# Layer 2's attention along sequences: scores and weights one group ahead, z two groups ahead, the reset gate in the values' banks

## The chip, the cores and the metric

One core of one Trainium2 chip runs the whole kernel, a decoder of four layers in one launch. The metric is the device time of one execution in microseconds; the time before is the median of three runs, 2582.14 us (2580.97 to 2588.17). A profile was taken of one more execution.

## The reference, cut to what matters

Each layer has a self-attention, a cross-attention and a feed-forward block with routed experts, on x of 64 sequences of 64 positions and 128 features (4096 columns of 128 on the chip). The change touches the last part of layer 2's self-attention:

```python
xn = layernorm(x) * ln_w + ln_b
v  = silu(xn @ Wv.T + bv)                      # 256 wide
mx = ema(xn)
base = mx @ Wmx.T + bmx                        # u 128, z 128, r 256, hx 128
u, z, r, hx = sigmoid(base_u), silu(base_z), silu(base_r), base_hx
q, k = z * qk_gamma[0] + qk_beta[0], z * qk_gamma[1] + qk_beta[1]
attn = laplace(q @ k.T / L + bias)             # 0.5 * (1 + erf(...))
h = attn @ v
h = silu(hx + (h * r) @ Wh.T + bh)
x = x + residual + u * (h - residual)
```

The weights are formed as gelu(t)/t of a shifted and scaled score t, since gelu(t)/t is half of 1 + erf(t/sqrt 2); u is formed with tanh, since sigmoid(a) is 0.5 + 0.5 tanh(a/2).

## The kernel before, in words

`l2_attn` first normalises twice and averages along time; the change leaves these alone. Its last stage walks over 8 groups g of 512 columns, that is of 8 sequences. No order is planned at run time: each engine has its own program, written out by hand, a loop over groups 0 to 6 and a last group apart (`turns`), and the engines meet through semaphores alone. All queues are in order.

For one group TensorE does, in this order: the scores (L1882, 8 small products into bank 6), the values of the next group (L1857 the bias, L1859 the products, banks 0 and 1), the projection hx (L1887, bank 7), h = weights times values (L1893, 8 products into banks 2 and 3), u and z of the next group (L1866, banks 4 and 5), the two products with Wh added onto bank 7 (L1899, L1900) and the two halves of the next group's reset gate r (L1870, banks 2 and 3 again). Each operand is float32, so that one product is two instructions in the trace.

ScalarE does gelu (L1933), silu of the values (L1910), tanh for u (L1916), silu of z (L1918), silu of bank 7 (L1941, into `l2a_h_new`), silu of the two halves of r (L1923). Gelu lies in another activation table than the rest, so there are two table loads a group.

VectorE does four operations that turn scores into t and 1/t (L1963, L1967, L1969, L1971), the weights (L1976, two halves), the update gate 0.5 + 0.5 tanh (L1978), h times r out of banks 2 and 3 (L1980), the next group's queries and keys from z (L1952), and the update of x in four operations on `l2a_h_new` (L1987 subtract, L1989 times gate, L1991 add, L1993 add into x).

GpSimd copies the normalised columns of the next group for the values' products (L1849); before the loop it also makes the bias rows (L1837 to L1844) that the first values' product waits for.

Before the loop come u, z and r of group 0, the queries and keys of group 0, and the values of group 0. Buffers are single: one `l2a_qk`, one `l2a_values`, one `l2a_weights`, one `l2a_r`, one `l2a_h_new`.

Of the kernel before, what the change touches and what calls it, by code (L numbers as in the profile page):

```python
# [95 lines left out]
def count(n):  # L96

    return n + 1
# [1608 lines left out]
def l2_attn(k, toeplitz):  # L1707
# [3 lines left out]
    nc = k.nc  # L1711
    SIGMA, MU = 0.282095, 0.707107
    with ExitStack() as outer:
        hs = outer.enter_context(nc.sbuf_tensor("l2a_h", [D, T], F32))
        xn = outer.enter_context(nc.sbuf_tensor("l2a_xn", [D, T], F32))
        mx = k.h
# [86 lines left out]
        with Stage(nc) as st:  # L1803
            (zeroed, bias_step, bias_cast, staged, v_mm, v_sb, uz_mm, r_mm, uz_sb, r_sb, qk_ready, s_mm, shifted, at_zero, t_ready, inverted,
             g_ready, a_ready, gate_ready, h_mm, r_ready, o_mm, o_sb, less, gated, summed) = st.sem(*["l2a_" + n for n in (
                 "zeroed@pool bias_step@pool bias_cast@pool staged@pool v_mm@pe v_sb@act uz_mm@pe r_mm@pe uz_sb@act r_sb@act qk_ready@dve s_mm@pe shifted@dve at_zero@dve t_ready@dve inverted@dve g_ready@act "
                 "a_ready@dve gate_ready@dve h_mm@pe r_ready@dve o_mm@pe o_sb@act less@dve gated@dve summed@dve").split()])
# [5 lines left out]
            uz = st.sb("l2a_u_z", [D, 2, GW])  # L1813
            rg = st.sb("l2a_r", [D, 2, GW])
            ug = st.sb("l2a_update_gate", [D, GW])
# [9 lines left out]
            def turns(eng, step):  # L1825

                with eng.Fori(0, G - 1) as g:
                    step(g, False)
                step(G - 1, True)

            with st.block() as block:
# [19 lines left out]
                @block.tensor  # L1851
                def _(pe):
                    def values(g):
                        pe.wait_ge(staged, count(g + 1))
                        pe.wait_ge(v_sb, count(g))
# [7 lines left out]
                    def update_and_z(g):  # L1863
                        pe.wait_ge(uz_sb, count(2 * g))
                        for i in range(2):
                            nc.tensor.matmul(k.bank(4 + i), k.w(f"l2a_wmx{i}"), of_group(mx, g)).then_inc(uz_mm, 1)  # L1866

                    def reset(g):
                        for i in range(2):
                            nc.tensor.matmul(k.bank(2 + i), k.w(f"l2a_wmx{2 + i}"), of_group(mx, g)).then_inc(r_mm, 1)  # L1870

                    update_and_z(0)
                    reset(0)
                    pe.wait_ge(bias_cast, count(1))
                    values(0)

                    def step(g, last):
                        pe.wait_ge(qk_ready, count(g + 1))
                        for t in range(TPG):
                            for b in range(2):  # L1880
                                c = slice(t * 128 + b * 64, t * 128 + b * 64 + 64)
                                m = nc.tensor.matmul(k.bank(6)[b * 64:b * 64 + 64, t * S:t * S + S], qk[:, 1, c], qk[:, 0, c])  # L1882
                        m.then_inc(s_mm, 1)
                        if not last:
                            values(g + 1)
                        pe.wait_ge(o_sb, count(g))
                        nc.tensor.matmul(k.bank(7), k.w("l2a_wmx4"), of_group(mx, g), start=True, stop=False)  # L1887
# [19 lines left out]
                def _(act):  # L1907
                    def values(g):
                        act.wait_ge(v_mm, count(g + 1))
# [3 lines left out]
                    def update_and_z(g):  # L1913

                        act.wait_ge(uz_mm, count(2 * g + 1))
                        nc.scalar.activation(uz[:, 0], k.bank(4), ACT.Tanh, bias=hb[:, 1:2], scale=0.5).then_inc(uz_sb, 1)  # L1916
                        act.wait_ge(uz_mm, count(2 * g + 2))
                        nc.scalar.activation(uz[:, 1], k.bank(5), ACT.Silu, bias=k.w("l2a_bmx1")).then_inc(uz_sb, 1)  # L1918

                    def reset(g):  # L1920
                        for i in range(2):
                            act.wait_ge(r_mm, count(2 * g + (i + 1)))
                            nc.scalar.activation(rg[:, i], k.bank(2 + i), ACT.Silu, bias=k.w(f"l2a_bmx{2 + i}"))\  # L1923
                                .then_inc(r_sb, 1)

                    nc.scalar.preload_act_table(ACT.Silu)
                    update_and_z(0)
                    reset(0)
                    values(0)

                    def step(g, last):
                        act.wait_ge(t_ready, count(g + 1))
                        nc.scalar.activation(tt[:, 2], tt[:, 0], ACT.Gelu).then_inc(g_ready, 1)  # L1933
                        act.wait_ge(h_mm, count(g + 1))
                        if not last:
                            values(g + 1)
                            act.wait_ge(gate_ready, count(g + 1))
                            update_and_z(g + 1)
                        act.wait_ge(summed, count(g))
                        act.wait_ge(o_mm, count(g + 1))  # L1940
                        nc.scalar.activation(hh[:, :], k.bank(7), ACT.Silu, bias=hb[:, 0:1]).then_inc(o_sb, 1)  # L1941
                        if not last:
                            reset(g + 1)
# [4 lines left out]
                def _(dve):  # L1948
                    def queries_keys(g):
                        dve.wait_ge(uz_sb, count(2 * g + 2))  # L1950
# [5 lines left out]
                    queries_keys(0)  # L1956
                    t0, eq, ge = (tt[:, i] for i in range(3))
                    dve.wait_ge(zeroed, count(1))

                    def step(g, last):  # L1960

# [9 lines left out]
                        nc.vector.reciprocal(eq, t0).then_inc(inverted, 1)  # L1971
                        dve.wait_ge(inverted, count(g + 1))
                        dve.wait_ge(g_ready, count(g + 1))
                        for b in range(2):
# [3 lines left out]
                        nc.vector.tensor_scalar(ug[:, :], uz[:, 0], 0.5, 0.5, ALU.mult, ALU.add).then_inc(gate_ready, 1)  # L1978
                        dve.wait_ge(h_mm, count(g + 1))
                        nc.vector.tensor_tensor(rg[:, :, :], k.ps[:, 2 * 512:4 * 512].rearrange("p (c n) -> p c n", c=2),  # L1980
                                                rg[:, :, :], ALU.mult).then_inc(r_ready, 1)
                        if not last:
                            queries_keys(g + 1)

                        dve.wait_ge(gate_ready, count(g + 1))
# [3 lines left out]
                        nc.vector.tensor_tensor(hh[:, :], hh[:, :], ug[:, :], ALU.mult).then_inc(gated, 1)  # L1989
                        dve.wait_ge(gated, count(g + 1))  # L1990
                        nc.vector.tensor_tensor(hh[:, :], hh[:, :], of_group(hs, g), ALU.add).then_inc(summed, 1)  # L1991
                        dve.wait_ge(summed, count(g + 1))
                        nc.vector.tensor_tensor(turned_back(k.x, g), turned_back(k.x, g),  # L1993
                                                hh[:, :].rearrange("p (s l) -> p s l", l=S), ALU.add)

                    turns(dve, step)

# [540 lines left out]
```

## Time and profile before

| | |
|---|---|
| runs, median of 3 | 2582.14 us (2580.97 to 2588.17) |
| the profiled execution | 2589.13 us, of it 2587.3 us span |
| mean granted TensorE clock | 0.913 |
| TensorE busy over the span | 2201.0 us (85%) |
| VectorE busy | 1542.3 us (60%) |
| ScalarE busy | 1109.1 us (43%) |
| GpSimd busy | 370.7 us (14%) |
| the stage of the change | from 995.5 to 1132.3 us |

The profile is of one execution. Busy time is what instructions of an engine cover; matmul ends are modelled, so that two back-to-back matmuls overlap a little in it and start-to-start differences are the better durations. PEclk is the share of the full TensorE clock that was granted (1.00 is 2.4 GHz, 0.50 is 1.2 GHz). In a row of the timeline the bracket gives the idle time of the engine ahead of the instruction and what released it.

### The profile page before, as it was taken

The page shows a single profiled execution, that of the slowest core. Times are in us where ns is not written, and L with a number is a line of the kernel's source. Part 1 is how long each engine was busy: PE and PEld are TensorE (multiplying, and loading weights), DVE is VectorE, ACT ScalarE, POOL GpSimd, SP SyncE. Part 2 cuts the span into 40 slices and gives each one's busy share as a digit, 9 for nine tenths or more (in the row PEclk, how much of TensorE's full clock was granted, in tenths as well). Part 3 has the DMA queues.
Part 4 walks back from the last instruction along what each step waited for, and adds up shares of the span by engine and source line. Part 5 has one row for each costly group of instructions (what it writes and reads, how often), then busy time and mean ns, then how long its engine had stood idle before and what let it go on. Part 6 is the DMA issues. An engine that isn't in the chain of part 4 may idle for free. (4 is left out here: it accounts for less than half of the span.)

```text
span 2587.3 us, 45247 instructions
## 1 busy us (share of the span) xinstructions
PE 2201.0 (85%) x16226; PEld 1228.9 (47%) x16226; DVE 1542.3 (60%) x2066; ACT 1109.1 (43%) x1823; POOL 370.7 (14%) x336
## 2 busy tenths in 40 slices
PE   6998888896877988767888799999898768899999
PEld 3664335533664346435666444444363365344443
DVE  3986247765873353649999445555553485655555
ACT  4664455413763354446677322222554413322222
POOL 1440012010101001004555000000001201400000
PEclk7999899897997978878999799999998967999999
DMA  4000000055427300000000021111100000133333
GB/s 192 2 2 5 0 0 2 1 182 163 116 79 104 93 1 1 0 1 2 3 3 2 1 59 50 51 49 49 59 1 0 0 1 0 43 104 108 104 108 89
DMA packets 66383, 118.32 MB, mean 46 GB/s; under 512 B 23184, under 2 KB 23184, under 8 KB 65552
## 3 DMA queue, kind: packets, MB, share of 16 engines
q1 hardware_dynamic: 66256, 116.50, 15.5%
q8 instruction: 96, 1.57, 0.3%
q14 instruction: 31, 0.25, 0.0%
HBM read 97.01 MB, written 19.46 MB: 45 GB/s over the span
## 5 line engine op out<-in xcount | busy, mean ns | idle before, releaser
L930 PE MATMUL banks<-h_normed,weights_experts 128*128 (+1 forms) x512 | 264.2, 598 | 8.6 <-PEq L1087 8.6
L933 PE MATMUL banks<-h_normed,weights_experts 128*128 (+1 forms) x512 | 263.2, 596 | 0.0
L966 ACT ACTIVATE l3f_activated<-banks 128x512 f32<-128x512 f32 x128 | 76.5, 597 | 259.7 <-PE banks L930 259.7
L966 ACT ACTIVATE l2f_activated<-banks 128x512 f32<-128x512 f32 x128 | 76.4, 597 | 258.8 <-PE banks L930 258.8
L1010 DVE TENSOR_TENSOR l2f_multiplied<-l2f_activated,banks 128x512 f32<-128x512 f32 x128 | 87.8, 686 | 147.1 <-PE banks L933 147.1
L1010 DVE TENSOR_TENSOR l3f_multiplied<-l3f_activated,banks 128x512 f32<-128x512 f32 x128 | 87.9, 687 | 146.2 <-PE banks L933 146.2
L930 PEld LDWEIGHTS banks<-h_normed,weights_experts 128*128 128x128 f32 x512 | 97.9, 192 | 131.7 <-issue 131.7
L933 PEld LDWEIGHTS banks<-h_normed,weights_experts 128*128 128x128 f32 x512 | 98.0, 191 | 124.0 <-issue 124.0
L158 PE MATMUL banks<-x_residual,weights_first 128*128 128x512 f32 (+1 forms) x192 | 114.3, 706 | 37.8 <-DMA weights_first<-packed_first 11.5
L369 POOL TENSOR_TENSOR l2x_probs<-l2x_probs,l2x_small 128x1024 f32<-128x1024 f32 x64 | 121.7, 1903 | 138.8 <-DVE l2x_small L668 138.8
L939 PE MATMUL banks<-l2f_hidden,weights_experts 128*128 128x512 f32 x256 | 131.5, 595 | 5.4 <-DVE l2f_hidden L1017 5.4
L939 PE MATMUL banks<-l3f_hidden,weights_experts 128*128 128x512 f32 x256 | 131.5, 595 | 5.4 <-DVE l3f_hidden L1017 5.4
L214 DVE TENSOR_TENSOR h_normed<-x_residual,banks (+1 forms) x96 | 65.5, 683 | 59.7 <-PE banks L158 59.7
L223 DVE TENSOR_TENSOR h_normed<-h_normed,banks (+1 forms) x88 | 60.5, 688 | 63.2 <-ACT banks L191 63.2
L1017 DVE TENSOR_TENSOR l3f_hidden<-l3f_multiplied,l3f_gates_spread 128x512 f32<-128x512 f32 x128 | 88.6, 692 | 7.4
L1017 DVE TENSOR_TENSOR l2f_hidden<-l2f_multiplied,l2f_gates_spread 128x512 f32<-128x512 f32 x128 | 88.6, 692 | 6.1 <-DMA l2f_gates_spread<-l2f_gate_rows 0.3
L188 ACT ACTIVATE banks<-banks,weights_first (+1 forms) x128 | 83.8, 655 | 14.4 <-PE banks L163 14.3
L158 PEld LDWEIGHTS banks<-x_residual,weights_first 128*128 128x128 f32 x192 | 41.6, 224 | 95.5 <-issue 95.5
L414 PE MATMUL banks<-l2x_keys_spread,l2x_queries_spread 32*128 32x128 f32 x1024 | 50.1, 313 | 43.1 <-DVE l2x_probs L660 36.0
L658 DVE TENSOR_REDUCE l2x_small<-banks 128x16 f32<-128x1024 f32 x64 | 75.3, 1176 | 17.8 <-PE banks L414 17.8
L939 PEld LDWEIGHTS banks<-l2f_hidden,weights_experts 128*128 128x128 f32 x256 | 48.0, 190 | 69.4 <-issue 66.5
L939 PEld LDWEIGHTS banks<-l3f_hidden,weights_experts 128*128 128x128 f32 x256 | 48.0, 190 | 69.4 <-issue 66.5
(484 smaller groups left out, 4596.9 us busy)
## 6 DMA issues: line engine op xcount, KB each, us to landing
l3f_gates_spread<-l3f_gate_rows SPq DMA_DIRECT2D x128, 256.0 KB, 3.5
relative_scores<-l1r_rows SPq DMA_DIRECT2D x64, 256.0 KB, 3.9
l1x_rel<-relative_scores SPq DMA_DIRECT2D x64, 256.0 KB, 3.9
l2f_gates_spread<-l2f_gate_rows SPq DMA_DIRECT2D x64, 256.0 KB, 3.4
l1f_gates_spread<-l1f_gate_rows SPq DMA_DIRECT2D x64, 128.0 KB, 3.0
weights_shared<-packed_shared SPq DMA_DIRECT2D x1, 4255.0 KB, 23.6
l2k_toeplitz<-l2k_rows SPq DMA_DIRECT2D x2, 2048.0 KB, 23.2
weights_experts<-packed_l3f SPq DMA_DIRECT2D x1, 3472.0 KB, 10.9
```

The source lines that it names most:

```text
L158: nc.tensor.matmul(k.ps[:, c], mean_w, src[:, c]).then_inc(mean_ready, 1)
L188: nc.scalar.activation(v, v, ACT.Ln, bias=eps).then_inc(logged, 1)
L214: nc.vector.tensor_tensor(dst[:, c], src[:, c], k.ps[:, c], ALU.subtract).then_inc(centred, 1)
L223: nc.vector.tensor_tensor(dst[:, c], dst[:, c], k.ps[:, c], ALU.mult).then_inc(scaled, 1)
L369: nc.gpsimd.tensor_tensor(p, p, small[:, 2, m % 4].unsqueeze(2).broadcast_to([128, H, S]), ALU.mult).then_inc(p_ready, 1)
L658: nc.vector.tensor_reduce(mx, raw, AX.X, ALU.max).then_inc(max_ready, 1)
L930: m = nc.tensor.matmul(k.bank(i % 2), w1, hg)
L933: nc.tensor.matmul(k.bank(2 + i % 2), w3, hg).then_inc(rest_mm, 1)
L939: m = nc.tensor.matmul(k.bank(6), chunks[i][3], final(chunks[i])[:, i % 2], start=(i == 0), stop=(i == n - 1 and tail is None))
L966: ins = nc.scalar.activation(a[:, i % 2], k.bank(i % 2), func)
L1010: nc.vector.tensor_tensor(m1[:, i % 2], a[:, i % 2], k.bank(2 + i % 2), ALU.mult)\
L1017: nc.vector.tensor_tensor(m2[:, i % 2], (m1 if w3 is not None else a)[:, i % 2], spread[:, sel % RING], ALU.mult).then_inc(hidden, 1)
```

## The change: what it does

The order of the work in the last stage of `l2_attn` is written anew; what is computed stays.

- TensorE in step g: scores of g+1, h of g, z of g+2, values of g+1, u of g, hx of g, the products with Wh of g, reset gate of g+1. Before the first step come z of 0, values of 0, scores of 0, z of 1, reset gate of 0.
- The reset gate goes into banks 0 and 1, the values' banks, once the values there have been read, and no more into banks 2 and 3. u (bank 5) and z (bank 4) have semaphores of their own; before they shared one.
- ScalarE in step g: gelu of g+1, z of g+2, values of g+1, tanh of g, silu of bank 7 of g, reset gate of g+1.
- VectorE in step g: scores to t and 1/t of g+1, h times r of g, weights of g+1, the update of x of g-1, queries and keys of g+2; the last group's update comes after the loop.
- The update gate and its buffer go. In place of L1978, L1989 and L1991 there are two scalar_tensor_tensor operations: (tanh + 1) times the difference, and 0.5 times that plus the residual.
- `turns` writes out step 0, a loop over steps 1 to 5, step 6 and step 7 (before: a loop over 0 to 6, and step 7).

```diff
             def turns(eng, step):
-                with eng.Fori(0, G - 1) as g:
-                    step(g, False)
-                step(G - 1, True)
+                step(0, False, True, True)
+                with eng.Fori(1, G - 2) as g:
+                    step(g, True, True, True)
+                step(G - 2, True, True, False)
+                step(G - 1, True, False, False)
...
+                    z(0)
+                    pe.wait_ge(bias_cast, count(1))
+                    values(0)
+                    scores(0)
+                    z(1)
+                    reset(0)
+
+                    def step(g, before, next, later):
+                        if next:
+                            scores(g + 1)
                         pe.wait_ge(v_sb, count(g + 1))
-                        pe.wait_ge(r_sb, count(2 * g + 2))
+                        pe.wait_ge(r_ready, count(g))
                         pe.wait_ge(a_ready, count(g + 1))
                         ...                                    # h
                         m.then_inc(h_mm, 1)
-                        if not last:
-                            update_and_z(g + 1)
+                        if later:
+                            z(g + 2)
+                        if next:
+                            values(g + 1)
+                        pe.wait_ge(u_sb, count(g))
+                        nc.tensor.matmul(k.bank(5), k.w("l2a_wmx0"), of_group(mx, g)).then_inc(u_mm, 1)
+                        pe.wait_ge(o_sb, count(g))
+                        nc.tensor.matmul(k.bank(7), k.w("l2a_wmx4"), of_group(mx, g), start=True, stop=False)
                         pe.wait_ge(r_ready, count(g + 1))
                         ...                                    # Wh
-                        if not last:
+                        if next:
                             reset(g + 1)
...
+                    def reset(g):                              # TensorE
+                        pe.wait_ge(v_sb, count(g + 1))
+                        for i in range(2):
+                            nc.tensor.matmul(k.bank(i), k.w(f"l2a_wmx{2 + i}"), of_group(mx, g)).then_inc(r_mm, 1)
...
+                    def step(g, before, next, later):          # ScalarE
+                        if next:
+                            gelu(g + 1)
+                        if later:
+                            z(g + 2)
+                        if next:
+                            values(g + 1)
+                        act.wait_ge(gated, count(g))
+                        act.wait_ge(u_mm, count(g + 1))
+                        nc.scalar.activation(uz[:, 0], k.bank(5), ACT.Tanh, bias=hb[:, 1:2], scale=0.5).then_inc(u_sb, 1)
+                        act.wait_ge(added, count(g))
                         act.wait_ge(o_mm, count(g + 1))
                         nc.scalar.activation(hh[:, :], k.bank(7), ACT.Silu, bias=hb[:, 0:1]).then_inc(o_sb, 1)
-                        if not last:
+                        if next:
                             reset(g + 1)
...
+                    def step(g, before, next, later):          # VectorE
+                        if next:
+                            shift(g + 1)
+                        dve.wait_ge(h_mm, count(g + 1))
+                        dve.wait_ge(r_sb, count(2 * g + 2))
+                        nc.vector.tensor_tensor(rg[:, :, :], k.ps[:, 2 * 512:4 * 512]...
+                        if next:
+                            weights(g + 1)
+                        if before:
+                            update(g - 1)
+                        if later:
+                            queries_keys(g + 2)
```

## Rows read from the trace of the kernel before

**Rows 1.** Waits between 1008.12 and 1119.36: total us, times, longest.

```profile
PE banks L1893 <- DVE l2a_weights L1976: 25.5, 8, 5.1
```

**Rows 2.** Busy time by window: seven groups; one group's TensorE work; a late group; feed-forward.

```profile
core 0: us, PE busy (x) PEld busy (x) DVE busy (x) ACT busy (x) POOL busy (x), PEclk, DMA share, GB/s
1008.12:1119.36 111.24, 86.39 (x383) 52.48 (x383) 68.70 (x99) 50.73 (x63) 3.07 (x5) 0.87 0.00 0
1038.31:1049.07 10.76, 10.76 (x56) 6.51 (x56) 6.42 (x10) 6.77 (x8) 0.53 (x1) 1.00 0.00 0
...
1102.46:1119.36 16.90, 11.82 (x47) 6.98 (x47) 9.62 (x15) 7.33 (x9) 0.00 (x0) 0.80 0.00 0
1600.00:1620.00 20.00, 20.00 (x48) 8.77 (x47) 10.62 (x16) 4.78 (x8) 0.00 (x0) 1.00 0.16 52
```

**Rows 3.** Timeline of TensorE, one group at full clock (start, us, engine, line).

```profile
1038.31 2.02 PE L1893 MATMUL banks<-l2a_weights,l2a_values 128*128 128x128 f32 x16 [3.35 <-DVE l2a_weights L1976]
1040.17 1.88 PE L1866 MATMUL banks<-h_normed,weights_shared 128*128 x4
...
1043.61 1.88 PE L1870 MATMUL banks<-h_normed,weights_shared 128*128 x4
1045.41 0.69 PE L1882 MATMUL banks<-l2a_qk 128*64 128x64 f32 x16
1046.03 0.39 PE L1857 MATMUL banks<-l2a_value_bias,l2a_ones 96*128 96x512 bf16 x1
...
1048.21 1.02 PE L1887 MATMUL banks<-h_normed,weights_shared 128*128 x2
1052.58 1.83 PE L1893 MATMUL banks<-l2a_weights,l2a_values 128*128 128x128 f32 x13 [3.35 <-DVE l2a_weights L1976]
```

**Rows 4.** Timeline of VectorE over one group without a GpSimd copy beside it.

```profile
1089.46 1.22 DVE L1980 TENSOR_TENSOR l2a_r<-banks,l2a_r 128x1024 f32<-128x1024 f32 x1 [3.47 <-PE banks L1893]
1093.03 1.00 DVE L1952 TENSOR_SCALAR l2a_qk<-l2a_u_z,weights_shared 128x512 f32<-128x512 f32 x2 [2.35 <-ACT l2a_u_z L1918]
1094.96 0.69 DVE L1987 TENSOR_TENSOR l2a_h_new<-l2a_h_new,l2a_h 128x512 f32<-128x512 f32 x1 [0.93 <-ACT l2a_h_new L1941]
...
1098.42 0.43 DVE L1963 SCALAR_TENSOR_TENSOR l2a_t<-banks,l2a_bias 128x256 f32<-128x256 f32 x1
...
1101.46 0.85 DVE L1976 TENSOR_TENSOR l2a_weights<-l2a_t 64x256 f32<-64x256 f32 x2
1102.34 0.43 DVE L1978 TENSOR_SCALAR l2a_update_gate<-l2a_u_z 128x512 f32<-128x512 f32 x1
```

**Rows 5.** Timeline: the same VectorE operations with GpSimd working beside them.

```profile
999.72 1.50 DVE L1952 TENSOR_SCALAR l2a_qk<-l2a_u_z,weights_shared 128x512 f32<-128x512 f32 x2 [16.12 <-ACT l2a_u_z L1918]
...
1006.81 1.17 DVE L1976 TENSOR_TENSOR l2a_weights<-l2a_t 64x256 f32<-64x256 f32 x2
```

**Rows 6.** Timeline of the stage's start, up to the first h.

```profile
995.58 3.38 PE L1866 MATMUL banks<-h_normed,weights_shared 128*128 128x512 f32 x4 [1.92 <-ACTq L82]
...
997.29 0.69 ACT L1916 ACTIVATE l2a_u_z<-banks,l2a_hx_bias 128x512 f32<-128x512 f32 x1 [1.07 <-PE banks L1866]
...
1000.35 0.10 PEld L1857 LDWEIGHTS banks<-l2a_value_bias,l2a_ones 96*128 96x128 bf16 x1 [0.24 <-POOL l2a_value_bias L1844]
...
1008.12 1.13 PE L1893 MATMUL banks<-l2a_weights,l2a_values 128*128 128x128 f32 x8 [0.62 <-DVE l2a_weights L1976]
```

**Rows 7.** Timeline of the stage's end, from the last h.

```profile
1119.36 3.40 PE L1893 MATMUL banks<-l2a_weights,l2a_values 128*128 128x128 f32 x16 [5.08 <-DVE l2a_weights L1976]
...
1130.42 1.25 DVE L1993 TENSOR_TENSOR x_residual<-x_residual,l2a_h_new 128x512 f32<-128x512 f32 x1
```

**Rows 8.** ScalarE by line in the stage (count, busy us, mean ns, idle before).

```profile
L1923 ACT ACTIVATE l2a_r<-banks,weights_shared 128x512 f32<-128x512 f32 x16 | 11.0, 688 | 2.6 <-PE banks L1870 1.8
L1933 ACT ACT_TABLE_LOAD x8 | 10.3, 1283 | 0.1
...
L1933 ACT ACTIVATE l2a_t<-l2a_t 128x256 f32<-128x256 f32 x8 | 3.3, 416 | 15.3 <-DVE l2a_t L1969 15.3
```

More of the change, by code:

```diff
@@ L1803, in l2_attn @@
         with Stage(nc) as st:
[L1804 to L1807, printed above, removed]
+            (zeroed, bias_step, bias_cast, staged, v_mm, v_sb, z_mm, z_sb, u_mm, u_sb, r_mm, r_sb, qk_ready, s_mm, shifted, at_zero, t_ready,
+             inverted, g_ready, a_ready, h_mm, r_ready, o_mm, o_sb, less, gated, summed, added) = st.sem(*["l2a_" + n for n in (
+                 "zeroed@pool bias_step@pool bias_cast@pool staged@pool v_mm@pe v_sb@act z_mm@pe z_sb@act u_mm@pe u_sb@act r_mm@pe r_sb@act "
+                 "qk_ready@dve s_mm@pe shifted@dve at_zero@dve t_ready@dve inverted@dve g_ready@act a_ready@dve h_mm@pe r_ready@dve o_mm@pe "
+                 "o_sb@act less@dve gated@dve summed@dve added@dve").split()])
             xg = st.sb("l2a_xn_group", [D, GW])
@@ L1814, in l2_attn @@
             rg = st.sb("l2a_r", [D, 2, GW])
-            ug = st.sb("l2a_update_gate", [D, GW])
             qk = st.sb("l2a_qk", [D, 2, GW])
@@ L1861, in values, with scores @@
                         m.then_inc(v_mm, 1)
-                    def update_and_z(g):
-                        pe.wait_ge(uz_sb, count(2 * g))
+                    def reset(g):
+                        pe.wait_ge(v_sb, count(g + 1))
                         for i in range(2):
[L1866 to L1877, printed above, removed]
+                            nc.tensor.matmul(k.bank(i), k.w(f"l2a_wmx{2 + i}"), of_group(mx, g)).then_inc(r_mm, 1)
+                    def scores(g):
                         pe.wait_ge(qk_ready, count(g + 1))
+                        pe.wait_ge(shifted, count(g))
                         for t in range(TPG):
@@ L1907, in _, with z @@
                 def _(act):
+                    def z(g):
+                        act.wait_ge(qk_ready, count(g))
+                        act.wait_ge(z_mm, count(g + 1))
+                        nc.scalar.activation(uz[:, 1], k.bank(4), ACT.Silu, bias=k.w("l2a_bmx1")).then_inc(z_sb, 1)
                     def values(g):
+                        act.wait_ge(h_mm, count(g))
                         act.wait_ge(v_mm, count(g + 1))
@@ L1911, in values @@
                             .then_inc(v_sb, 1)
[L1913 to L1918, printed above, removed]
                     def reset(g):
+                        act.wait_ge(o_mm, count(g))
@@ L1921, in reset @@
                         for i in range(2):
                             act.wait_ge(r_mm, count(2 * g + (i + 1)))
-                            nc.scalar.activation(rg[:, i], k.bank(2 + i), ACT.Silu, bias=k.w(f"l2a_bmx{2 + i}"))\
+                            nc.scalar.activation(rg[:, i], k.bank(i), ACT.Silu, bias=k.w(f"l2a_bmx{2 + i}"))\
                                 .then_inc(r_sb, 1)
-                    nc.scalar.preload_act_table(ACT.Silu)
-                    update_and_z(0)
-                    reset(0)
@@ L1929, in _, with gelu @@
-                    values(0)
-                    def step(g, last):
+                    def gelu(g):
                         act.wait_ge(t_ready, count(g + 1))
                         nc.scalar.activation(tt[:, 2], tt[:, 0], ACT.Gelu).then_inc(g_ready, 1)
-                        act.wait_ge(h_mm, count(g + 1))
-                        if not last:
+                    nc.scalar.preload_act_table(ACT.Silu)
+                    z(0)
+                    values(0)
+                    z(1)
+                    reset(0)
@@ L1948, in _ @@
                 def _(dve):
+                    t0, eq, ge = (tt[:, i] for i in range(3))
                     def queries_keys(g):
-                        dve.wait_ge(uz_sb, count(2 * g + 2))
+                        dve.wait_ge(z_sb, count(g + 1))
+                        dve.wait_ge(s_mm, count(g))
                         for i in range(2):
@@ L1954, in queries_keys, with shift @@
                         m.then_inc(qk_ready, 1)
[L1956 to L1960, printed above, removed]
+                    def shift(g):
                         dve.wait_ge(s_mm, count(g + 1))
@@ L1971, in step, with weights @@
                         nc.vector.reciprocal(eq, t0).then_inc(inverted, 1)
+                    def weights(g):
                         dve.wait_ge(inverted, count(g + 1))
@@ L1977, in step, with update @@
                         m.then_inc(a_ready, 1)
[L1978 to L1985, printed above, removed]
+                    def update(g):
+                        dve.wait_ge(u_sb, count(g + 1))
                         dve.wait_ge(o_sb, count(g + 1))
```

27 lines of the change are left out of this document (16 added, 11 removed).

## The prediction

> **What bounds the kernel now.** I read the busy time by window first, then the waits of the stage, then the timelines of TensorE and VectorE over one group. No transfer is under way in the stage (DMA share 0.00 and 0 GB/s [rows 2]), so engines alone set its length. The first h begins at 1008.12 [rows 6], the eighth at 1119.36 [rows 7]: seven group periods in 111.24 us, 15.9 each. The reader is to see that no engine is full over them: of 111.24 us VectorE is busy 68.70, ScalarE 50.73, TensorE 86.39 [rows 2]. The engines take turns. TensorE stands 25.5 us, eight times some 3.3, in front of h until the weights come from VectorE [rows 1], and that wait is the tail of a chain: h, h times r, the Wh products, silu, the update of x, the next scores' four operations, the weights, the next h.
>
> One group shows the size of it. From h at 1038.31 TensorE works without a gap until hx is through: h 1.86 (to 1040.17), four projections in 3.44 (to 1043.61, 0.86 each), reset gate 1.80 (to 1045.41), scores 0.62, values 2.18 (to 1048.21), hx 0.86, which ends at 1049.07. That is 10.76 us of work, all at clock 1.00 [rows 2], and then 3.5 us of nothing until the next h at 1052.58 [rows 3]: a period of 14.27.
>
> The second loss is the clock. In the group from 1102.46 to 1119.36 the same work is done at a mean granted clock of 0.80 and the period is 16.90; over all seven the clock is 0.87 [rows 2]. The engine fell to the lower level after standing in front of h. At 14.27 each the seven periods would be 99.9, so 11.3 of the 111.24 us are this slow clock, and 24.6 (7 times 3.51) are the wait itself.
>
> **The change, part by part.** Times below are offsets from the start of the scores of group g+1 on TensorE, at full clock.
>
> *TensorE, the loop.* The work is the same; only the order differs. Scores to 0.62, h to 2.48, z to 3.34, values to 5.52, u to 6.38, hx to 7.24, Wh to 8.96, reset gate to 10.76. What each waits for: h needs weights made a step earlier, so the 25.5 us go. What would be late next is named by following the other engines against these times.
>
> *VectorE.* One step is now 3.04 for t and 1/t (1098.42 to 1101.46), 1.26 for h times r, 0.88 for the weights, 3.46 for the update (1094.96 to 1098.42), 1.00 for queries and keys [rows 4], together 9.64. The update gate, 0.43 [rows 4], goes; the two scalar_tensor_tensor operations that replace its neighbours are priced as these, 0.69, by the nearest shape-free comparison: at 256 columns the one on scores took 0.43 [rows 4], and 256 more columns bring it to about 0.69 as they do for a subtraction. Then VectorE stands while its new keys go through the scores: I take 0.15 for the hand-over (weights end 1102.31, h begins 1102.46 [rows 2, 4]), 0.69 for the scores [rows 3] and 0.05 back, 0.89. So its ring is 10.53, only 0.23 under TensorE's 10.76. The GpSimd copy, which starts when the values are multiplied (5.52), falls beside the weights or the update. Beside GpSimd the weights took 1.17 in place of 0.85, and queries and keys 1.50 in place of 1.00 [rows 4, 5]. None of it gives 10.53, the first 10.85, both 11.35. I take 10.85, since the copy meets one of them and the operation nearest to it in time is the weights. The period is then VectorE's, 10.85, with TensorE within 0.1 of it.
>
> *h times r* comes at 0.7 + 3.04 = 3.8 and ends at 5.0; the Wh products want it at 7.24. *ScalarE* is busy about 7.3 a group [rows 2] with both table loads inside; its silu of bank 7 must now wait for the previous group's add into x (at about 9.4 with the copy's cost 9.7), so the two reset halves end near 11.9, which is 1.0 into the next step, and h times r asks for them at 3.8. The next table load and gelu (1.28 and 0.42 [rows 8]) end by 2.8, and the weights ask at 5.0. The values' silu ends near 6.6, and the reset gate, which now overwrites banks 0 and 1, asks at 8.96. Each of these new waits has 2 us or more of cover; if the cover were gone, each would cost its lateness once per group, to VectorE or to TensorE, behind whose waiting instruction the whole rest of the step is queued.
>
> *Clock.* A TensorE that is given work without a pause holds 1.00: 20.00 of 20 us busy at 1.00 in the feed-forward, 10.76 of 10.76 here [rows 2]. So I take 1.00 for the loop, and the 11.3 us come back too.
>
> *Sum for the seven periods.* Six at 10.85, and the last without scores and z (10.76 less 0.62 and 0.86): 9.28. Together 74.4 against 111.24: 36.8 saved.
>
> *The start* gets longer. The first projection needed 1.7 us (995.58 to 997.29), half clock, and before, u, z and r ran on until the values could start at 1000.35, when the bias rows came [rows 6]. Now only z of group 0 stands there, so TensorE idles 3 us before 1000.35 and I expect the values at the low level: 4.36 to 1004.71, scores to 1005.33, z of 1 to 1006.2, reset gate to 1007.9, its last silu (0.69) to 1008.65, table load (1.28) to 1009.95, gelu (0.42) to 1010.4 [rows 8], weights to 1011.3, first h at 1011.4. At full clock the same chain gives 1009.2. Against 1008.12 that is 1.1 to 3.3 late; I take 3.3, since the projection before it was slow as well.
>
> *The end.* Before, 12.31 from the last h (1119.36) to the last add into x (1130.42 + 1.25) [rows 7]. After, two updates follow: the last h at 85.2 past 1000; reset halves for it by 87.1, as the silu ahead of them waits for the add of group 5; h times r to 88.4; update of 6 to 91.9; silu 0.69; update of 7 to 96.2. That is 11.0, so 1.3 saved.
>
> Sum: 36.8 - 3.3 + 1.3 = 34.8 us. The profiled execution took 2589.13 us (span 2587.3 and 1.8 around it), which gives 2554.3. It stands 7.0 above the median of the runs shown; I cannot place that excess in this stage, so I take the 34.8 off the median: 2547.3. If the excess did lie in the slow-clock periods here, the median would gain 28 and come to 2554.
>
> Here the Trainium skill speaks against the forecast. Its page "TensorE: Matmul & The Clock Gate", Part 1 (the section on a second failure mode, PSUM-queue depth-cycling), says that a loop going round the banks with many small pauses can let the clock swing between its levels although the engine looks busy. This loop goes round seven banks with a dozen waits a step. The trace does not bear it out where TensorE is fed, as the two rows at 1.00 say. By the page the time would be that of the first rival.
>
> **The rivals.** *The clock keeps swinging.* Small pauses of TensorE, one per wait, keep the mean granted clock at the 0.80 of the late groups [rows 2]. For it: 0.80 and 0.87 are what this stage has. Against it: the drops come after stands in front of h, and these go. Then the periods are 10.76 / 0.80 = 13.45, the last 11.6, together 92.3: 18.9 saved, less 2.0 for start and end: 16.9, so 2565.
>
> *The engines still take turns.* Buffers stay single, so a ring I have put at 2 us of slack might close after all (say the silu of bank 7 behind the add into x, then the reset gate, then h times r). The period stays at 14.27 but the pauses are short and the clock holds. Saved 11.3 - 2.0 = 9.3: 2573. Against it: every ring I followed through is under 10.9.
>
> *The other side: half clock throughout.* If the pauses are such that TensorE stays at the 1.2 GHz level for the whole loop, its work, which is now what the period consists of, takes 21.5 a group and 18.6 for the last: 147.7, 36.4 more than before, with start and end some 40: 2622. It decides from a mean clock of 73.84 / 109.2 = 0.68 downwards (73.84 is the seven periods' work at full clock; 109.2 the 111.24 less the 2.0 of start and end). For it: the stage's first projection took 1.7 us [rows 6], twice the 0.86. Against it: the lowest mean of a group is 0.80, with a far idler TensorE.
>
> **How the numbers follow.** The forecast 0.74, with its own range 2541 to 2555: 1.1 for the start in place of 3.3 and a period of 10.76 give 2544.6, a period of 11.35 gives 2550, and the place of the profiled run's 7 us moves either by some 4. The swinging clock 0.13 (2565), turns 0.07 (2573), half clock 0.02 (2622), something unseen 0.04, split between no change and slower. What a measurement can tell from no change is about 0.3%, 7.7 us: the first three lie beyond it, though the third only just, so I give faster 0.93, within 0.04, slower 0.03. The range 2540 to 2566 holds the forecast and the swinging clock.
>
> **What would show it.** In the trace after: h starts 10.8 to 10.9 apart (right), 13 to 14 apart (a rival); no wait of TensorE over 0.3 us in front of h; granted clock 1.00 from the second h on; VectorE busy above 85% of the loop; the scores waiting for queries and keys by a few tenths at most; the first h near 1011; the stage's last add near 1096. If VectorE waits long for the reset gate's silu, or ScalarE for the add into x with TensorE idle behind it, the slack I computed is wrong. If h comes 10.9 apart and the total still moves by less than 25 us, the loss lies in later stages, where I assume nothing changes.

## The result, and the profile after

| | before | after |
|---|---|---|
| median of 5 runs each, us | 2584.08 (2580.97 to 2590.18) | 2555.20 (2541.72 to 2557.51) |
| ratio, 95% interval | | 0.9879 (0.9854 to 0.9904) |
| profiled execution, us (span) | 2589.13 (2587.3) | 2541.72 (2539.9) |
| the stage, first matmul to last add into x | 136.09 | 102.68 |
| of it: start, up to the first h | 12.54 | 16.46 |
| seven group periods, first h to eighth | 111.24 | 75.43 |
| end, from the eighth h | 12.31 | 10.79 |

The forecast was 2547.3 with 2540 to 2566. The medians differ by 28.9 us; a second comparison of the same two kernels (below) gave 36.4. The stage itself became 33.4 us shorter, 33.1 by a second profile of the kernel after; 34.8 had been forecast. Both are taken against the one profile of the kernel before.

The two profiles differ by 47.4 us, which is more than the stage gives. The other 14 lie in code that the change does not touch: 12.0 ahead of the stage (its first matmul is at 983.57 in place of 995.58) and 2.0 behind it. So every comparison below is made inside the stage, and whole times only say whether the stage's gain arrives.

The busy time by window, after: the stage, its seven periods, one period, the loop's full-clock part (start:end length, busy us of each engine, granted clock, DMA share, GB/s).

```profile
core 0: us, PE busy (x) PEld busy (x) DVE busy (x) ACT busy (x) POOL busy (x), PEclk, DMA share, GB/s
983.57:1086.25 102.68, 90.53 (x448) 55.72 (x448) 74.17 (x104) 56.59 (x71) 10.85 (x15) 0.95 0.00 0
1000.03:1075.46 75.43, 75.43 (x375) 47.26 (x375) 60.43 (x85) 48.05 (x60) 5.29 (x6) 0.98 0.00 0
1023.15:1033.93 10.78, 10.78 (x60) 6.62 (x57) 9.25 (x13) 7.34 (x10) 0.91 (x1) 1.00 0.00 0
1012.38:1066.00 53.62, 53.62 (x280) 32.92 (x278) 46.31 (x65) 36.42 (x46) 4.52 (x5) 1.00 0.00 0
```

Against [rows 2] three columns tell the story: TensorE's busy time now equals the length of the window, in every row but the first; the clock over the seven periods is 0.98 where it was 0.87, and 1.00 from the second h on; and the period is 10.78 where it was 15.9. That makes TensorE the likely bound, which is tested below. VectorE is busy 46.31 of 53.62, 86%.

The waits of the seven periods, after (engine, line and awaited engine: total us, times, longest):

```profile
DVE l2a_t L1981 <- PE banks L1881: 10.3, 6, 4.6
ACT l2a_h_new L1961 <- DVE x_residual L2008: 8.6, 6, 1.5
...
PE banks L1899 <- DVE l2a_weights L1996: 1.7, 1, 1.7
```

The wait of [rows 1], 25.5 us in eight pieces, is now one piece of 1.7, in front of the first h. VectorE waits for the scores and ScalarE for the add into x; neither holds TensorE.

TensorE over one step, after (start, us, engine, line, operation). It has no idle time in front of any row:

```profile
1022.54 0.69 PE L1881 MATMUL banks<-l2a_qk 128*64 128x64 f32 x16
1023.15 2.05 PE L1899 MATMUL banks<-l2a_weights,l2a_values 128*128 128x128 f32 x16
1025.04 1.02 PE L1858 MATMUL banks<-h_normed,weights_shared 128*128 x2
...
1029.79 1.02 PE L1911 MATMUL banks<-l2a_r,weights_shared 128*128 128x512 f32 x2
...
1031.51 1.88 PE L1873 MATMUL banks<-h_normed,weights_shared 128*128 x4
1033.32 0.69 PE L1881 MATMUL banks<-l2a_qk 128*64 128x64 f32 x16
```

It is the work of [rows 3] in another order: from scores to scores 10.78, where [rows 3] had 10.76 of work and then a stand of 3.35 in front of h.

VectorE over the same step, after (in brackets the idle time ahead and what ended it):

```profile
1023.27 0.42 DVE L1981 SCALAR_TENSOR_TENSOR l2a_t<-banks,l2a_bias 128x256 f32<-128x256 f32 x1 [1.15 <-PE banks L1881]
...
1026.19 1.16 DVE L2022 TENSOR_TENSOR l2a_r<-banks,l2a_r 128x1024 f32<-128x1024 f32 x1
1027.27 0.84 DVE L1996 TENSOR_TENSOR l2a_weights<-l2a_t 64x256 f32<-64x256 f32 x2
1028.14 0.69 DVE L2002 TENSOR_TENSOR l2a_h_new<-l2a_h_new,l2a_h 128x512 f32<-128x512 f32 x1
1028.87 0.98 DVE L2004 SCALAR_TENSOR_TENSOR l2a_h_new<-l2a_u_z,l2a_h_new 128x512 f32<-128x512 f32 x1
...
1031.91 0.99 DVE L1975 TENSOR_SCALAR l2a_qk<-l2a_u_z,weights_shared 128x512 f32<-128x512 f32 x2
1034.05 0.43 DVE L1981 SCALAR_TENSOR_TENSOR l2a_t<-banks,l2a_bias 128x256 f32<-128x256 f32 x1 [1.16 <-PE banks L1881]
```

The only pause is the one in front of the shift. Queries and keys end at 1032.90, but the scores that read them start at 1033.32, since TensorE is still at the reset gate (the row at 1031.51): of the 1.15 some 0.4 lies between these two, a hand-over included, and the rest is the scores and the hand-over back. How much of the 0.4 is slack is measured below.

The start, TensorE, after:

```profile
983.57 1.10 PE L1858 MATMUL banks<-h_normed,weights_shared 128*128 128x512 f32 x2 [2.04 <-issue]
988.50 0.61 PE L1864 MATMUL banks<-l2a_value_bias,l2a_ones 96*128 96x512 bf16 x1 [3.84 <-POOL l2a_value_bias L1847]
...
992.88 0.79 PE L1881 MATMUL banks<-l2a_qk 128*64 128x64 f32 x16
```

and the first two h of it:

```profile
1000.03 3.63 PE L1899 MATMUL banks<-l2a_weights,l2a_values 128*128 128x128 f32 x16 [1.74 <-DVE l2a_weights L1996]
...
1012.38 2.05 PE L1899 MATMUL banks<-l2a_weights,l2a_values 128*128 128x128 f32 x16
```

TensorE stands 3.84 until the bias rows come; the values then take 4.38 (988.50 to 992.88); the first h comes 16.46 after the first matmul and itself runs at the low level, 3.63 in place of 2.05. That makes the first period 12.35 (the next product starts 3.47 after this h, 1.89 after the second, so 1.6 is lost); the five after it are 10.77, the last 9.21.

### The profile page after: what moved, and what is told of

Read it like the earlier page. It is cut to its first block and busy times, and to the rows that moved or that the text cites. A ratio compares the mean times of both kernels' runs of the same rounds, so it can differ in the third digit from the quotient of the medians.

```text
span 2539.9 us, 45253 instructions
## 1 busy us (share of the span) xinstructions
PE 2174.5 (86%) x16226; PEld 1216.7 (48%) x16226; DVE 1535.1 (60%) x2058; ACT 1107.2 (44%) x1821; POOL 369.5 (15%) x336
## 5 line engine op out<-in xcount | busy, mean ns | idle before, releaser
L158 PE MATMUL banks<-x_residual,weights_first 128*128 128x512 f32 (+1 forms) x192 | 109.1, 676 | 37.3 <-DMA weights_first<-packed_first 11.3
```

Source lines behind the costliest of these rows:

```text
L158: nc.tensor.matmul(k.ps[:, c], mean_w, src[:, c]).then_inc(mean_ready, 1)
```

## Experiments

Where "unused products" are added, they go into a bank that is overwritten before it is read. Each kernel ran beside the kernel before on the same chip.

**How much of the gain is the clock?** The kernel before, with its order kept, and TensorE given something to do while it stands in front of h:

```diff
                         pe.wait_ge(r_sb, count(2 * g + 2))
+                        for _ in range(3):
+                            nc.tensor.matmul(k.bank(2), k.w("l2a_wmx2"), of_group(mx, g))
                         pe.wait_ge(a_ready, count(g + 1))
```

> The kernel before, with three unused products (512 columns each, into bank 2, which h then overwrites) ahead of h, where TensorE stood some 3.5 us. The order is not changed. Theory (a third of the gain is the clock, which fell after the stands in front of h): granted clock over the seven periods rises from 0.87 to 0.98 or more, the periods become 14.3 to 14.5 each and first h to eighth h takes 100 to 102 us in place of 111. Rival (the slow stretches have another cause, or short pauses suffice for them): the clock stays under 0.92 and the seven periods take 108 us or more; where the three products themselves run slow and push h back, more than 111.

Measured: 2571.19 (10 runs) against 2584.2 (13), ratio 0.9955 (0.9936 to 0.9975). The seven periods came out a little under the 100 to 102 that were expected. By window they are:

```profile
1012.15:1111.03 98.88, 92.49 (x425) 51.91 (x423) 67.61 (x98) 50.31 (x63) 3.08 (x5) 1.00 0.00 0
```

and two h of it on TensorE's timeline:

```profile
1026.26 2.05 PE L1895 MATMUL banks<-l2a_weights,l2a_values 128*128 128x128 f32 x16 [0.68 <-DVE l2a_weights L1978]
...
1040.46 2.05 PE L1895 MATMUL banks<-l2a_weights,l2a_values 128*128 128x128 f32 x16 [0.68 <-DVE l2a_weights L1978]
```

The chain of turns is still there: h every 14.2, and the unused work ends 0.68 before the weights. Only the clock changed, 0.87 to 1.00, and 12.4 of the 111.24 us are gone. So of the 35.8 that the change takes off the seven periods, about 12 are the clock and the other 23 the wait itself, near the prediction's split (11.3 and 24.6). The whole stage is 10.4 shorter, since the products also stand ahead of the first h and hold it back by 1.8.

**What carries the gain: scores made early, or the update put off?** The changed kernel, with the update of x done in its own step again:

```diff
                         if next:
                             weights(g + 1)
-                        if before:
-                            update(g - 1)
+                        update(g)
                         if later:
                             queries_keys(g + 2)
...
-                    update(G - 1)
```

> The changed kernel, but VectorE does the update of x of group g in step g, not in step g+1. Theory (the gain needs the deferral, since the Wh products end at 9.0 in the step and the update, then queries and keys, then scores hang on them): the step becomes 9.0 + 0.7 + 3.5 + 1.0 + 0.2, about 14.4 at full clock, TensorE stands 3.7 us a step in front of the scores, and the clock may fall again; first h to eighth h 95 to 110 us in place of 75.4. Rival (making scores and weights early is enough by itself): under 80 us.

Measured: 2594.38 (one run), above all 13 runs of the kernel before beside it (highest 2591.22). Seven periods 113.37, longer than the 111.24 of before and than the 95 to 110 that were expected. TensorE and VectorE in one of them:

```profile
1048.14 3.78 PE L1899 MATMUL banks<-l2a_weights,l2a_values 128*128 128x128 f32 x16
...
1064.24 1.12 PE L1881 MATMUL banks<-l2a_qk 128*64 128x64 f32 x16 [3.84 <-DVE l2a_qk L1975]
```

```profile
1059.68 0.69 DVE L2002 TENSOR_TENSOR l2a_h_new<-l2a_h_new,l2a_h 128x512 f32<-128x512 f32 x1 [5.63 <-ACT l2a_h_new L1961]
```

and the window from that h to the next:

```profile
1048.14:1065.30 17.16, 13.32 (x59) 8.85 (x57) 9.09 (x13) 7.33 (x9) 0.61 (x1) 0.80 0.00 0
```

The stand has only moved from h to the scores. VectorE waits 5.63 for the silu of this same group, the queries and keys are queued behind that update, and the scores behind them. To part this chain from its clock, the same kernel with three unused products after the reset gate:

```diff
                             reset(g + 1)
+                        if later:
+                            for _ in range(3):
+                                nc.tensor.matmul(k.bank(2), k.w("l2a_wmx2"), of_group(mx, g))
```

> The kernel that does the update of g in step g (17.1 us a period at a mean granted clock of 0.80), with three unused products into bank 2 behind the reset gate, where TensorE stood 3.8 us. Theory (14.4 of the 17.1 is the chain of waits, 2.7 the clock): clock 0.98 or more, periods 14.2 to 14.6. Rival (the chain alone is that long): 16.5 or more.

Measured: 2579.46 (one run); seven periods 98.84. Four of the periods, and two h:

```profile
1044.11:1102.88 58.77, 53.67 (x252) 31.06 (x248) 35.86 (x52) 29.34 (x36) 2.45 (x4) 1.00 0.00 0
```

```profile
1044.11 2.05 PE L1899 MATMUL banks<-l2a_weights,l2a_values 128*128 128x128 f32 x16
...
1058.82 2.05 PE L1899 MATMUL banks<-l2a_weights,l2a_values 128*128 128x128 f32 x16
```

14.7 a period at clock 1.00, a little over what was expected: the chain without the deferral is no shorter than the 14.27 of before [rows 3], and the 2.4 up to 17.1 are the clock. Over seven periods, both fed, it is 98.84 here and 98.88 in the order of before. So the rest of the change, the earlier scores and weights in it, does nothing by itself; with the update put off by a step as well, the turn-taking ends. What the deferral would give alone, in the old order, was not run. The expectation for the first of the two had been too low in two terms: its chain of 14.4 was 0.3 short, and its 110 left some 9 us for the clock, which took 14.5 (113.37 less 98.84).

**What are the other banks worth?** The reset gate projected into the banks of h, as before (left out below: the values wait for the values' silu of the group before instead of the reset gate's, and ScalarE reads the other banks):

```diff
...
                     def reset(g):
-                        pe.wait_ge(v_sb, count(g + 1))
                         for i in range(2):
-                            nc.tensor.matmul(k.bank(i), k.w(f"l2a_wmx{2 + i}"), of_group(mx, g)).then_inc(r_mm, 1)
+                            nc.tensor.matmul(k.bank(2 + i), k.w(f"l2a_wmx{2 + i}"), of_group(mx, g)).then_inc(r_mm, 1)
...
                         pe.wait_ge(v_sb, count(g + 1))
-                        pe.wait_ge(r_ready, count(g))
+                        pe.wait_ge(r_sb, count(2 * g + 2))
                         pe.wait_ge(a_ready, count(g + 1))
...
```

> The changed kernel, but the reset gate's projection goes back into banks 2 and 3, where h goes, so that h waits for the silu of the reset gate. In the trace of the changed kernel that silu ends 0.8 us into the step and h starts at 0.62. Theory (the banks are worth the difference): period 10.9 to 11.1 in place of 10.77, first h to eighth h 76.5 to 78. Rival (the banks are what frees the engines of each other): TensorE waits a microsecond or more per step, over 82 us.

Measured: 2552.26 (one run), seven periods 77.84, 2.4 more than after. Two h of it:

```profile
1038.06 2.05 PE L1898 MATMUL banks<-l2a_weights,l2a_values 128*128 128x128 f32 x16 [0.16 <-ACT l2a_r L1934]
...
1049.06 2.05 PE L1898 MATMUL banks<-l2a_weights,l2a_values 128*128 128x128 f32 x16 [0.16 <-ACT l2a_r L1934]
```

The h waits for ScalarE to have read its banks, the period is 11.00 in place of 10.78. The banks are the small part: 2.4 of some 36.

**Which engine sets the period?** First a VectorE operation more, the one that the change dropped (nothing reads its result; its buffer is left out below):

```diff
...
                         dve.wait_ge(o_sb, count(g + 1))
+                        nc.vector.tensor_scalar(ug[:, :], uz[:, 0], 0.5, 0.5, ALU.mult, ALU.add)
```

> The changed kernel with the old update gate's operation (0.43 us on VectorE, into a buffer that nothing reads) added at the head of the update. Theory A (the prediction's: VectorE's ring of 10.85 sets the period): period 11.2 to 11.3, first h to eighth h 78 to 78.5. Theory B (the trace's: TensorE's 10.77 sets it and VectorE has some 0.4 us to spare): period 10.77 to 10.9, 75.4 to 76.3.

Measured: 2550.91 (one run), seven periods 76.29. VectorE in one step:

```profile
1056.04 0.42 DVE L1982 SCALAR_TENSOR_TENSOR l2a_t<-banks,l2a_bias 128x256 f32<-128x256 f32 x1 [0.86 <-PE banks L1882]
...
1060.90 0.43 DVE L2003 TENSOR_SCALAR l2a_update_gate<-l2a_u_z 128x512 f32<-128x512 f32 x1
1061.24 1.10 DVE L2004 TENSOR_TENSOR l2a_h_new<-l2a_h_new,l2a_h 128x512 f32<-128x512 f32 x1
...
1066.98 0.42 DVE L1982 SCALAR_TENSOR_TENSOR l2a_t<-banks,l2a_bias 128x256 f32<-128x256 f32 x1 [0.86 <-PE banks L1882]
```

0.43 more of VectorE lengthens the period by 0.17 only (10.94, shift to shift, just over the 10.9 of theory B), and the pause in front of the shift shrinks from 1.15 to 0.86. VectorE had some 0.3 to spare; now it sets the period, and TensorE is no longer busy throughout:

```profile
1055.31:1066.25 10.94, 10.84 (x56) 6.62 (x57) 9.72 (x14) 7.21 (x10) 0.63 (x1) 1.00 0.00 0
```

Then 0.86 more of TensorE, z's projection issued twice:

```diff
                         pe.wait_ge(z_sb, count(g))
+                        nc.tensor.matmul(k.bank(4), k.w("l2a_wmx1"), of_group(mx, g))
                         nc.tensor.matmul(k.bank(4), k.w("l2a_wmx1"), of_group(mx, g)).then_inc(z_mm, 1)
```

> The changed kernel with z's projection done twice into the same bank, 0.86 us more on TensorE in each of steps 0 to 5. Theory B (TensorE sets the period): 11.63 in place of 10.77 and first h to eighth h 80.5 to 81. Theory A (VectorE's ring sets it, at 10.85 or more): 11.3 or less, 78.5 or less.

Measured: 2559.93 (one run). The seven periods, and one of them:

```profile
1008.53:1090.43 81.90, 81.90 (x386) 50.07 (x387) 60.44 (x85) 48.04 (x60) 4.63 (x6) 0.96 0.00 0
1034.69:1046.33 11.64, 11.64 (x63) 7.01 (x59) 9.27 (x13) 7.34 (x10) 0.77 (x1) 1.00 0.00 0
```

0.86 more on TensorE costs 0.86 per step, with nothing hidden: TensorE is the bound. (The sum is above the expected 80.5 to 81 because the first period took 14.53, at a mean granted clock of 0.79.)

**What makes the start long?** In the changed kernel the reset gate of group 0, with its silu, stands between the scores and the first gelu. One kernel puts it ahead of the wait for the bias rows (left out below: ScalarE's silu moves with it, and two waits of TensorE are fitted to the order):

```diff
                     z(0)
+                    reset(0)
                     pe.wait_ge(bias_cast, count(1))
                     values(0)
                     scores(0)
                     z(1)
-                    reset(0)
...
```

> The changed kernel with group 0's reset gate (projection and silu) ahead of group 0's values, in the time in which TensorE waits for the bias rows; the loop is not touched. In the trace of the changed kernel the first h starts 16.5 us after the stage's first matmul (12.5 before the change), its values take 4.4 us at half clock, and the reset gate's silu and the table load stand ahead of the first gelu. Theory (the start is the one part of the change that loses, by the slow clock and by the reset gate ahead of gelu): first matmul to first h 11.5 to 15 us, first h to eighth h 74 to 75.5, and the whole 2 to 5 us under the changed kernel. Rival (the start hangs on the bias rows and VectorE alone): 16 us or more, no difference.

A second one keeps the order and fills the stand with two unused products:

```diff
                     z(0)
+                    for _ in range(2):
+                        nc.tensor.matmul(k.bank(2), k.w("l2a_wmx2"), of_group(mx, 0))
                     pe.wait_ge(bias_cast, count(1))
```

> The changed kernel with two unused products (512 columns each, into bank 2) behind the first z, while TensorE waits for the bias rows. Theory (half of what the start loses is the clock): the values of group 0 take 2.2 us in place of 4.4 and the first h starts 13.8 to 14.8 us after the first matmul in place of 16.5. Rival (the clock stays low there whatever is fed): 16.2 to 17.5.

A third takes the first and also projects u and hx of group 0 in front of the loop (its first step leaves them out, which is not shown):

```diff
                     z(1)
+                    nc.tensor.matmul(k.bank(5), k.w("l2a_wmx0"), of_group(mx, 0)).then_inc(u_mm, 1)
+                    nc.tensor.matmul(k.bank(7), k.w("l2a_wmx4"), of_group(mx, 0), start=True, stop=False)
...
```

> As the kernel with group 0's reset gate ahead of its values, and with u and hx of group 0 projected before the first scores of group 1, where TensorE stood 2.9 us; nothing else moves. Theory (the first period is 12.4 us in place of 10.77 because TensorE comes to the first h from a stand and at the lower clock, and carries u and hx besides): first h to second h 10 to 11 us, the stage 97 to 98.5 in place of 99.4. Rival (VectorE and ScalarE set the first period): 12 us or more, the stage 99 or more.

Measured (the second row is the kernel as changed, run again beside the next two):

| | start | seven periods | stage | whole, ratio |
|---|---|---|---|---|
| changed | 16.46 | 75.43 | 102.68 | 0.9879 (0.9854 to 0.9904) |
| changed, again | 16.71 | 75.47 | 102.97 | 0.9868 (0.9848 to 0.9888) |
| reset gate first | 13.10 | 75.47 | 99.37 | 0.9852 (0.9831 to 0.9873) |
| stand filled | 14.00 | 75.40 | 100.18 | 2542.43, one run |
| reset, u and hx first | 13.10 | 72.10 | 95.99 | 0.9848 (0.9827 to 0.9869) |

The second row's run had this expectation, and gave 2550.30 against 2586.70, 36.4 less and so just over its 30 to 35:

> The changed kernel as it is, run beside the other on the same chip. Theory (the stage gains 33 us each time, and the rest of the difference between single runs comes from the clock in stages that the change leaves alone): the stage takes 101 to 105 us from the first matmul to the last add, whatever the whole execution takes, and the whole is 30 to 35 us under the kernel before. Rival (a part of the gain is lost again in later stages): the stage as said, the whole 25 to 29 us under.

The first h, TensorE, with the stand filled:

```profile
1003.12 3.60 PE L1901 MATMUL banks<-l2a_weights,l2a_values 128*128 128x128 f32 x16 [1.75 <-DVE l2a_weights L1998]
```

with the reset gate first:

```profile
1003.83 0.69 PE L1882 MATMUL banks<-l2a_qk 128*64 128x64 f32 x16 [2.87 <-DVE l2a_qk L1976]
1004.69 3.11 PE L1900 MATMUL banks<-l2a_weights,l2a_values 128*128 128x128 f32 x16 [0.17 <-DVE l2a_weights L1997]
```

and with u and hx first as well:

```profile
1007.82 1.02 PE L1892 MATMUL banks<-h_normed,weights_shared 128*128 128x512 f32 x2
...
1010.85 2.02 PE L1902 MATMUL banks<-l2a_weights,l2a_values 128*128 128x128 f32 x16 [0.17 <-DVE l2a_weights L2000]
```

Two causes, then. The low clock of the values: fed through, TensorE makes them in 2.3 and the start is 2.5 to 2.7 shorter than in the two rows of the changed kernel. And the reset gate's silu ahead of the first gelu: with it moved too, 3.4 to 3.6 shorter. With the reset gate first the wait in front of h itself is only 0.17, yet h is slow, 3.11: here TensorE stood 2.87 ahead of the scores. The u and hx in front shorten the first period from 12.4 to 9.0, 1.7 because they are done already and 1.6 because the first h and the z behind it now run at the high level (h 2.02). The expectations, 10 to 11 for this period and 97 to 98.5 for the stage, were missed on the good side: they put the 1.6 above 10.77 down to both causes, but every period carries u and hx, so the 1.7 comes off besides. The stage of this kernel is some 7 us shorter than that of the changed one. In whole times its interval overlaps those of the changed kernel; a gain over it is shown in the stage alone, in one profile each.

## Why the prediction was right

**Right, by its steps.** The stage saves 33.4, where 34.8 were forecast: seven periods 35.8 (36.8), start 3.9 longer (3.3), end 1.5 (1.3). The wait of [rows 1] is gone, the clock is 1.00 from the second h on, and the split into wait and clock is borne out by the fed kernel before. Two readings of rows were off without touching the sum: the eight waits of [rows 1] are not eight of some 3.3 (the first is 0.62 [rows 6], the last 5.08 [rows 7]), and the late group of [rows 2] is not the same work as the one at full clock, since no values are left to be made in it (47 instructions beside 56). The end was counted from a last h at 85.2, which is six periods of 10.76; with the forecast's 10.85 it is 85.8, but the 11.0 behind it is the same. The rings that were followed through stand where they were put, counted from the start of a step's scores: values' silu done at 6.8 (forecast 6.6), the reset halves 0.8 into the next step (1.0), h times r asked for them at 3.65 (3.8).

**Wrong in the engine.** "The period is then VectorE's, 10.85, with TensorE within 0.1 of it": it is TensorE's, 10.77. The size was off by 0.08 only, but the engine is the other one, as the two additions show (0.43 on VectorE cost 0.17, 0.86 on TensorE cost 0.86). VectorE's sum was too long in two terms: h times r takes 1.08 from start to next start, not 1.26, and t with 1/t 2.92, not 3.04. Together 0.30 of the 0.36 by which the ring was too long: it comes to 10.49 (9.63 of work and the pause of 0.86), 0.3 under TensorE. That the GpSimd copy meets one operation a step was right; it meets the update in place of the weights (0.98 beside 0.69).

**Mis-sized: the start.** Values at the low level were priced at 4.36 and took 4.38. The start is 0.6 longer than forecast all the same, in pieces of 0.2 and less: the bias rows, the scores, z, the reset gate and the hand-over to h each come a little later. What was left out is that the first h falls to the low level too, after a stand of 1.74 where the prediction allowed 0.3: 1.6 in the first period. Part of the agreement over the seven periods is luck: the wrong engine put 0.5 too much on six periods, which hid a third of this 1.6.

**Where the 7.9 us between 2547.3 and 2555.2 are.** 1.9 are the median of before, which is 2584.08 in the comparison and was 2582.14 when the forecast was made. 1.4 are the stage. The other 4.5 lie within the spread of single runs: two comparisons of the same pair gave 28.9 and 36.4, and the stage's 33 lies in both intervals. The profiled execution's 7.0 us over the median were left out of the sum. Had they lain in this stage, the median would gain 28, which is what the first comparison shows; the second speaks against it. With one profile of before this stays open.

**The rivals.** The swinging clock did not come: 1.00 over 53.62 us of the loop. The Trainium skill's page "TensorE: Matmul & The Clock Gate", Part 1, on PSUM-queue depth-cycling, tells of a kernel that goes round the banks and whose small pauses let the clock swing. This loop goes round the banks too (all eight; the prediction counts seven), and the trace shows no swing; but it shows no pause of TensorE either, so it does not test the page. The kernels with one pause a step, of 0.16, 0.7 and 1.3 us, held 1.00 as well. Engines still taking turns did not come either, but the kernel whose update is not put off shows how near it is: one step moved, and the period is 14.7, or 17.1 with the clock. Half clock throughout did not come.

## What to carry to other kernels

A stand of TensorE can cost twice, once as time and once as a slow clock on what follows; price the two apart, and test the second by filling the stand with unused products. Making an input a step earlier gains nothing while its own inputs are queued behind the old wait on another engine: follow the queue, not only the data. Where two engines' sums lie within a few tenths, lengthen each by a known amount to learn which is the bound, and compare inside the stage when the rest of the kernel varies by more than the effect.

## What the runs showed of the hardware

- Work that nothing reads made a kernel faster: 2.7 us of unused products per step took 12.4 us off seven periods. Of the stands seen once per step, those of 3.8 us went with a mean granted clock of 0.80, those of 0.7 (fed before) and of 1.3 (fed, not deferred) with 1.00. The length of the one stand does not settle it: in the kernel before, after the same 3.35 us, the h at 1038.31 took 2.02 and its period had a clock of 1.00 [rows 2, 3], while two periods on, at a mean clock of 0.80, h took 3.75:

```profile
1068.52 3.75 PE L1893 MATMUL banks<-l2a_weights,l2a_values 128*128 128x128 f32 x16 [3.35 <-DVE l2a_weights L1976]
```

- A VectorE operation on 512 columns took 0.98 and 1.10 beside a GpSimd copy, in the two rows shown above at 1028.87 and 1061.24, and without one 0.69 (the last row of the first fence below; the subtraction at 1094.96 in [rows 4]). Which of the two began first seems to count: the subtraction at 1028.14 was under way when the copy of 1028.40 began, kept its 0.69, and that copy took 0.91; the one at 1061.24 began behind the copy of 1061.17, which took 0.63. Times on GpSimd are rough, and this was not tested. From the changed kernel, then from the kernel with the gate's operation:

```profile
1028.40 0.91 POOL L1852 COPY l2a_xn_group<-l2a_xn 128x512 f32 x1 [9.87 <-PE banks L1866]
...
1071.96 0.69 DVE L2004 SCALAR_TENSOR_TENSOR l2a_h_new<-l2a_u_z,l2a_h_new 128x512 f32<-128x512 f32 x1
```

```profile
1061.17 0.63 POOL L1853 COPY l2a_xn_group<-l2a_xn 128x512 f32 x1 [10.33 <-PE banks L1867]
```

- Identical code ahead of the stage took between 983.57 and 997.82 us in the twelve profiled executions. One and the same kernel, the changed one, has 983.57 and 991.19. The four whose seven periods take over 98 us all lie at 995.58 or later, but so does the one with the shortest stage, at 997.75; with one or two executions of each, no relation to the kernel is shown. In the first 250 us the mean granted clock was 0.92 in the profile of before and 0.95 in that of after.
